# Cross-attention's key mask as a 97th row of the packed scores operands, in a decoder block on eight cores

**Profiler page.** The page is one execution under the profiler, slowest core; times in us unless marked ns, Lnnn a source line. Parts: engine busy times, 40 slices in busy tenths (PEclk is TensorE's granted clock), DMA queues, the critical chain, the costliest instruction groups (busy, mean ns, idle before and its releaser), DMA issues.

```text
span 440.7 us, 9110 instructions; the slowest of 8 cores (437.7 to 440.7 us)
## 1 busy us (share of the span) xinstructions
PE 423.1 (96%) x3184; PEld 394.5 (90%) x3184; DVE 321.0 (73%) x772; ACT 304.4 (69%) x777; POOL 130.6 (30%) x167
## 2 busy tenths in 40 slices
PE   6999999999999999999999999889999999999992
PEld 6999998999998999999899999889889889899872
DVE  2798876688777689797999889978998636331226
ACT  3579776687776597988787886988889753322241
POOL 0134022202223053226250245440562354221002
PEclk9999999999999999999999999999999999999998
DMA  7934421051331076507460665054651541000002
GB/s 218 300 105 148 142 97 49 22 194 50 103 135 32 22 179 174 150 20 201 115 160 0 165 197 131 1 144 145 144 176 55 186 141 45 1 1 1 0 1 95
DMA packets 18029, 46.75 MB, mean 106 GB/s; under 512 B 2752, under 2 KB 3520, under 8 KB 17984
## 3 DMA queue, kind: packets, MB, share of 16 engines
q1 hardware_dynamic: 17984, 46.17, 36.0%
HBM read 32.53 MB, written 1.05 MB: 76 GB/s over the span
## 4 chain that ended last, share of the span: by engine, by line
PE 87%; DVE 7%; ACT 3%; DMA 2%; issue 2%; SPq 0%; ACTq 0%; DVEq 0%
PE job L285 50%; PE out L817 9%; PE probsT L654 8%; PE scores L285 5%; PE probsT L285 4%; PE scores L794 4%; PE scores L772 3%; PE job L654 2%; DMA stage<-in_w 2%; ACT probs L949 1%; DVE pT_lo L1221 1%; DVE scores L1208 1%; DVE x L1312 1%; DVE x L1302 1%; DVE region L1163 0%
## 5 line engine op out<-in xcount | busy, mean ns | idle before, releaser
L285 PE MATMUL job<-region,ring 128*128 128x256 f32 x960 | 126.4, 285 | 2.1 <-DVE ring L1029 2.1
L285 PEld LDWEIGHTS job<-region,ring 128*128 128x128 f32 x960 | 118.8, 191 | 4.1 <-DVE ring L1029 2.4
L1032 POOL TENSOR_TENSOR ring<-stage,ring 128x1024 fp32r<-128x1024 f32 x25 | 60.0, 2406 | 87.8 <-ACT ring L889 76.2
L1221 DVE TENSOR_TENSOR pT_lo<-probsT,pT_hi 128x512 fp32r<-128x512 f32 x96 | 65.3, 684 | 12.4 <-ACT pT_hi L958 11.9
L958 ACT ACTIVATE pT_hi<-probsT 128x512 fp32r<-128x512 f32 x96 | 57.1, 599 | 20.5 <-PE probsT L654 16.4
L949 ACT ACTIVATE probs<-scores,neg_max 128x256 f32<-128x256 f32 x128 | 59.6, 478 | 5.7 <-DVE neg_max L1208 2.7
L654 PE MATMUL probsT<-ident,probs 128*128 128x128 f32 x384 | 56.8, 273 | 0.0
L817 PE MATMUL out<-pT_hi,region 128*128 128x256 f32 x192 | 54.3, 305 | 1.1 <-DVE pT_lo L1221 1.1
L1208 DVE CUSTOM_DVE_ANT_0 scores<-scores,mask_add 128x256 f32<-128x256 f32 x128 | 51.5, 443 | 0.9 <-PE scores L794 0.8
L285 PE MATMUL job<-ring,region 128*128 128x256 f32 x384 | 51.5, 285 | 0.0
L817 PE MATMUL out<-pT_lo,region 128*128 128x256 f32 x192 | 49.8, 282 | 0.0
(11 more groups left out here) (145 smaller groups left out, 753.3 us busy)
## 6 DMA issues: line engine op xcount, KB each, us to landing
stage<-in_w SPq DMA_DIRECT2D x47, 512.0 KB, 4.1
pack<-nat SPq DMA_DIRECT2D x96, 128.0 KB, 2.4
rows_sb<-in_rows SPq DMA_DIRECT2D x3, 768.0 KB, 6.7
stage<-in_acts SPq DMA_DIRECT2D x4, 512.0 KB, 4.5
rows_sb<-in_acts SPq DMA_DIRECT2D x2, 512.0 KB, 11.3
x<-in_x SPq DMA_DIRECT2D x2, 512.0 KB, 11.5
out<-x SPq DMA_DIRECT2D x4, 256.0 KB, 2.0
rows_sb<-in_w SPq DMA_DIRECT2D x1, 512.0 KB, 10.4
```

Of the source, the lines that this page charges most:

```text
L285: mm = pe.matmul(out, lhs[a], rhs[b], start=first and n == 0, stop=last and n == 2)
L1032: ins = eng.tensor_tensor(lo[:, rest], raw[:, rest], hi[:, rest], ALU.subtract)
L1221: dve.tensor_tensor(pT[1][:, g % 2, :, :], two(probsT_ps[g % 2]), pT[0][:, g % 2, :, :], ALU.subtract).then_inc(s_pT_lo, 1)
```

**Old kernel.**

| | before |
|---|---|
| time, median of 3 runs | 441.56 us (441.31 to 441.96) |
| the profiled execution | 442.46 us |
| its span, slowest core (all cores) | 440.7 us (437.7 to 440.7) |
| busy TensorE matmul (PE) / DVE / ACT / POOL | 423.1 / 321.0 / 304.4 / 130.6 us |
| chain that ended last | PE 87%, DVE 7%, ACT 3%, DMA 2%, issue 2% |

**Task.**

```python
# layer 0: cross-attention without mask, 16 heads of 64
normed = hidden * rsqrt(mean(hidden**2) + 1e-6) * norm_w
x = hidden + softmax(split(normed @ wq) @ split(kv @ wk).T) @ split(kv @ wv) merged @ wo
# layer 1, _mha, 16 heads of 32: once with q_in = kv_in = x (tgt_mask: a value per query and key),
# once with q_in = x, kv_in = ctx (src_mask: a value per key)
q, k, v = (split(linear(...)) for ...)
scores = einsum('bhqd,bhkd->bhqk', q, k) / sqrt(32)
scores = where(mask == 0, -1e9, scores)
attn = softmax(scores)
out = linear(merge(attn @ v), wo, bo)
# the block
x = layernorm(x + mha(x, x, tgt_mask)); x = layernorm(x + mha(x, ctx, src_mask))
x = layernorm(x + linear(relu(linear(x, w1, b1)), w2, b2))
```

**Modification.** The mask of the keys, 0 or -1e30, no longer goes through an addition on DVE in cross-attention. It is converted into one row of floats, and two more transfers per item write a row of ones and that row (for each of the eight heads) as row 96 of the packed tiles; the score matmul takes 97 rows. The factor 1/sqrt(32) goes into the query weights of cross-attention as they are split and, once, into the query bias. Both maxima of a head are then one negated reduction, and the exponential takes its scale as 1.0. Self-attention's maxima stay as they were. The first head of an item of cross-attention now waits for the transfers of row 96, which are issued behind the twelve others. PLAN is a new list, and the transfer of the bias columns stands third of the first loads. The diff, with PLAN cut to the parts spoken of:

```diff
-FIRST_LOADS = "p0 p1 p2 p3 cols p4 x0 p5 p6 p7 x1"
+FIRST_LOADS = "p0 p1 cols p2 p3 p4 x0 p5 p6 p7 x1"
...
 PLAN = """
-k0a rms0 f0 *cT0 *k0 f1 *q0 *xT0 k0b *v0 f2 q0a sumsq0 q0b f3 *xT1 v0a v0b
-s0 *cT1 q1a
-s1 rms1 *k1 e0 q1b e1 k1a sumsq1 k1b t0
++cT0 f0 f1 *k0 k0a *q0 f2 *xT0 k0b f3 *v0 q0a sumsq0 q0b *xT1 v0a
+s0 *cT1 v0b e0
+s1 q1a q1b k1a e1 sumsq1 *k1 t0
...
-s60 m10.1 e59 nv10 t58 e60 q12a
-s61 q12b out10
-s62 v12a t59 e61 a57 v12b a58
-s63 *k7 e62 mask.ca0 a59 wo10.0 e63 t60 +wo6
-s64 wo10.1 e64
+s60 m10.1 e59 nv10 e60 q12a q12b
+s61 t58 out10 t59 *q7 a57
+s62 e61 v12a v12b a58 +k7 t60 a59 wo10.0
+s63 e62 res.ca0 +wo6 wo10.1 q13a t61
+s64 e63
...
+SCALED = {("q", UNIT[i]) for i in range(NI) if ITEMS[i][0] == CA}
+MASK_ROW = 96
...
+        mask_row = mask_raw[:, 1, :].bitcast(F32R)
+        ones = sb("ones", [P, P])
...
+                    if layer == CA:
+                        sp.wait_ge(s_mask, 3 + ITEMS[i][2])
+                        row = slice(MASK_ROW, MASK_ROW + 1)
+                        sp.wait_ge(s_one_row, 1)
+                        sp.dma_start(pack[row, i % 2, 0:8 * S].bitcast(F32).rearrange("p (n t) -> p n t", t=P), ones[row, :].unsqueeze(
+                            1).to_broadcast([1, 8 * S // P, P])).then_inc(s_mask_row, 16)
+                        sp.dma_start(dst[row, 1, :, :].bitcast(F32), mask_row[row, :].bitcast(F32).unsqueeze(1).to_broadcast(
+                            [1, 8, S])).then_inc(s_mask_row, 16)
...
+                rows = MASK_ROW + 1 if layer == CA else MASK_ROW
+                if j == 0 and layer == CA:
+                    pe.wait_ge(s_mask_row, 32 * (i - 11))
...
-                    mm = pe.matmul(into, pk[0:96, 0, slot, t * P:(t + 1) * P], pk[0:96, 1, slot, :],
+                    mm = pe.matmul(into, pk[0:rows, 0, slot, t * P:(t + 1) * P], pk[0:rows, 1, slot, :],
                                    start=True, stop=True)
...
-                    ins = act.activation(hi[:, rest], raw[:, rest], ACT.Copy)
+                    ins = act.activation(hi[:, rest], raw[:, rest], ACT.Copy,
+                                         scale=SCORE_SCALE if name in SCALED else 1.0)
...
-                                         scale=rstd[:, b, t:t + 1] if layer == L0 else -1.0,
+                                         scale=rstd[:, b, t:t + 1] if layer == L0 else -1.0 if layer == SA else 1.0,
...
-                ins = eng.tensor_tensor(lo[:, rest], raw[:, rest], hi[:, rest], ALU.subtract)
+                if name in SCALED:
+                    ins = eng.scalar_tensor_tensor(out=lo[:, rest], in0=raw[:, rest], in1=hi[:, rest], op0=ALU.mult,
+                                                   scalar=SCORE_SCALE, op1=ALU.subtract)
+                else:
+                    ins = eng.tensor_tensor(lo[:, rest], raw[:, rest], hi[:, rest], ALU.subtract)
...
+                if n == 0:
+                    q_bias = cols_sb[:, COL_BIAS[(CA, "q")]:COL_BIAS[(CA, "q")] + KC]
+                    dve.tensor_scalar(q_bias, q_bias, SCORE_SCALE, None, ALU.mult).then_inc(s_bias, 1)
...
+                    wait_from(dve, s_mask_row, 64 * b)
+                    dve.tensor_scalar(mask_row[:, :], mask_raw[:, 0, :], 0.0, MASKED, ALU.is_equal,
+                                      ALU.mult).then_inc(s_mask, 1)
...
+                if layer == CA:
+                    dve.tensor_reduce(neg_max[:, hb, :], two(bank), AX.X, ALU.max, negate=True).then_inc(s_max, 1)
+                    return
                 for t in range(TB):
...
-                    ins = dve.tensor_tensor_reduce(out=part, in0=part, in1=mask_add[:, t if layer == SA else 0, :],
-                                                   scale=-float(HEAD[layer]) ** -0.5, scalar=3e38, op0=ALU.add,
+                    ins = dve.tensor_tensor_reduce(out=part, in0=part, in1=mask_add[:, t, :],
+                                                   scale=-SCORE_SCALE, scalar=3e38, op0=ALU.add,
                                                    op1=ALU.min, accum_out=neg_max[:, hb, t:t + 1])
```

**Effect.** Slower: a run takes 2.1% more time than it did.

The changed kernel takes 451.92 us (median of 4 runs) against 441.72 us: a ratio of 1.0214, 95% interval 1.0184 to 1.0245. It is 2.1% slower; 438.5 us was forecast. Some executions are slow on part of the cores, at a lower clock, whatever the kernel (one of the changed kernel took 482.09 us): the medians here include them and are at most 0.6 us longer for it, the ratios leave them out.

The account below looks back on a forecast made before the run. The prediction took TensorE to bound the kernel, busy for 423.1 of 440.7 us, so only its idle time could be won: 441.6 - 1.0 (start) - 2.2 (cross-attention gaps) = 438.4 us. It predicted 438.5 us, range 436.3 to 441.2.

Parts of the forecast that it names:

- no wait would come from the row: Cross-attention: an item's first head waits for the whole packing, but some 10 us of other TensorE work prevents a wait.
- a shorter chain would win 2.2 us: Cross-attention: shorter scores-maxima-exponential chain and the order made for it win half of 4.4 us of TensorE gaps, 2.2 us.
- the 4.4 us of gaps: TensorE's idle time in cross-attention: 1.57 us between 240 and 290 us, 2.83 us between 290 and 340 us.
- 6 us were reckoned: VectorE in cross-attention: one reduction per head saves 0.19 us, 32 x 0.19 = 6 us, not the bound.
- The forecast of 1.0 us at the start: Kernel start: two groups of fillers move into TensorE's wait for first weights; about 1.3 us leaves the path, 1.0 counted.
- The strongest way to the other side: New order opens gaps, packing or a weight piece a microsecond late at several places: 443.0 us; slower by over 0.2%: 0.10.

**Why the prediction was wrong.**

The forecast was 438.5 us, 0.7% faster; the kernel took 451.9 us, 2.1% slower. There are two causes of about equal size, taken in this sequence. First, the mask's row reaches the packed operands too late: with its two transfers issued ahead of the twelve others instead of behind them, and nothing else moved, the time fell to 446.8 us (1.0214 to 1.0089 of the kernel before). Second, the new order costs some 1% by itself: with the row's transfers first, the new order takes 446.8 us and the old one 442.8 us, and the old kernel with the new order alone takes 448.4 us (1.0118). With the old order and the row's transfers first nothing is lost or won (0.9986, 0.997 to 1.0002).

- **That no wait would come from the row was the step that failed first.** The prediction said that the first head of an item would wait for the whole packing instead of a quarter, that some 10 us of other TensorE work lay in between, and that so there would be no wait; the sum has nothing for it. The 10 us were right: TensorE had work from the end of the projections at 238.2 us until 249.3 us. The transfers were never sized. On the queue that issues them, twelve issues take 7.67 us (0.63 us each with the gaps), the two of the row 0.6 to 1.8 us and 0.7 us, and on the slowest core the last needs 3.0 us to land. From the low parts ready at 240.3 us to the row's landing at 252.9 us that is 12.6 us, and TensorE stood still for 3.59 us. The trace of the kernel before had the same 7.66 us of twelve issues at 242.1 us. The Trainium skill, page Trainium Kernel Development and Optimization, section Key Constraints, says that issuing transfers from several engines only saves the sequencer's issue time. No run here issued from another engine, and whether that would have helped is open: of the 12.6 us, 7.67 passed on the issuing queue, but the DMA engines were 0.91 busy meanwhile.
- **A stall can cost more than its length.** TensorE waited 2.3 to 5.3 us by core for the row. With the row's transfers first the cores' spans in the profiled executions are 0.1 to 5.9 us shorter, most on the slowest (449.9 to 444.0 us, for 5.1 us of waits), and the time of the slowest core fell by 1.25%, some 5.5 us. Behind that core's stall of 3.59 us the granted clock was 0.50, the lower of its two levels (1.2 GHz), and twelve matmuls took 2.76 us, against 1.60 to 1.67 us at 1.00. With the row late in the old order, three stalls of over 5 us each (16.0 to 17.3 us by core) came with a clock of 0.84 from 300 to 340 us, and the kernel took 465.0 us, 22 us more than with the row's transfers first. The Trainium skill, page TensorE: Matmul & The Clock Gate, Part 1, says that the clock gate passes either half or all of the pulses, never a share in between; the trace agrees, with 0.50 in two whole stretches of 1 us and 1.00 from 257 to 260 us, if the values between (0.69 and 0.64) are taken as means.
- **That a shorter chain would win 2.2 us failed in its own right.** The prediction took the reduction at 0.68 us in place of two instructions of 0.43 us, 0.19 us less per head (its own rows give 0.18), and gave half of the 4.4 us of gaps back. The size of the step was right: the reduction took 0.682 us. VectorE's busy time fell by 3.4 us, where 6 us were reckoned. But with the old order and the row's transfers first, TensorE's waits for exponentials between the second batch's first transposes and the feed-forward's are the same three as before, 0.63, 1.16 and 0.83 us. At the longest the maxima were ready at 289.2 us and the exponential began at 290.9 us: ScalarE first did what the list puts ahead of it. That wait was bound by ScalarE's place in the list, not by VectorE. What cross-attention won by the change, some 0.5 us, was lost in self-attention, where the low part of a scaled query weight on VectorE, 1.19 us, held up a head's maxima.
- **That the new order was on the whole a gain was taken for granted.** The forecast of 1.0 us at the start rests on a wait of 2.14 us for the first weights. That is the wait of the slowest core; on the other seven it was 0 to 1.5 us. In the changed kernel it is gone from the traces, but as a median over the eight cores self-attention's transposes start at 142.0 us, against 141.6 us before, and cross-attention at 230.7 against 230.9 us. So a gain at the start is not shown. Behind it the order loses 2 us between the transposes of the two batches of cross-attention (45.4 against 43.4 us) and 4.3 us from there to the feed-forward (51.5 against 47.1 us), with the row's transfers first in both.
- **What in the order costs.** The list sets the scores of cross-attention's first head further back, behind other work, which gives the late row time: with the row late the new order is 13 us faster than the old (451.9 against 465.0 us). With the row in time this has no use, and the order's cost remains. Three exponentials stand behind work that itself waits for TensorE; moving them up in ScalarE's order alone gave back 1.6 us (1.0089 to 1.0052 of the kernel before), of 4.6 us of direct waits. The rest, 4 us between the second batch's transposes and the feed-forward, is only in small part due to two pieces of weights whose low parts the new list makes on VectorE: with them back on GpSimd that stretch is 0.6 us shorter. In 2.4 of the 4 us TensorE is idle, and it waits there longest for VectorE's low parts of transposed probabilities (2.6 us, in the old order 0.4 us), while ScalarE waits 4.0 us for VectorE's maxima, in the old order for none. VectorE has no larger share of work there (busy for 0.86 of the stretch in both). That points to the arrangement of the heads; which entry of the list does it was not found.
- **The strongest way to the other side was named, and undersized.** The prediction gave new gaps, with the packing late by a microsecond at several places, 443.0 us; on the slowest core the row was late by 3.6 us at one place and by 1.5 us at another, the clock fell behind it, and the order cost as much again.

**What to carry to other kernels.**

Before a wait is moved to the end of a row of transfers, read the queue that issues them: count the issues, multiply by their measured length, add the landing of the last, and set this against the work that hides it. A small transfer with early inputs belongs ahead of large ones with late inputs. An order that is tuned around a late operand hides the lateness and keeps paying for it: run the new mechanism with the old order too. Of the four pairs of order and place of the row, the best was not the one that was forecast, and here it is no faster than the kernel before.

**What was not expected of the hardware.**

- Transfers of 128 KB within the chip's memory take 0.63 us each to issue on one queue (with the gaps), twelve of them 7.7 us, while one lands 2.3 us after its issue. The issue of a dozen takes longer than the landing of the last; whether the queue or the DMA engines, 0.91 busy meanwhile, set the pace is open.
- A transfer of a single row of 8 KB takes as long to issue (0.58 and 0.70 us) as one of 128 KB (0.59 us without the gap), and the row of the mask 2.0 to 3.0 us by core to land.
- A score matmul over 97 rows took 301 ns on average, one over 96 rows 298 ns.
